# Spline products laid side by side, a softmax by single features, and VectorE transposes in a GNN kernel

**Profiler page.** How to read it: one execution, slowest core, us unless ns; L and a number is a source line. 1 busy time by engine, 2 the same in 40 slices (tenths; PEclk the granted TensorE clock), 3 DMA queues, 4 the chain that set the end, 5 groups by cost and what they waited for, 6 DMA issues and landing times. The chain is left out here.

```text
span 7421.4 us, 40683 instructions
## 1 busy us (share of the span) xinstructions
PE 2718.2 (37%) x8381; PEld 1705.1 (23%) x8381; DVE 4213.2 (57%) x7608; ACT 1431.6 (19%) x2532; POOL 5253.5 (71%) x5117
## 2 busy tenths in 40 slices
PE   0000000045223200378734455666433466566322
PEld 0000000034111100133313333444333233333111
DVE  9999979941444610257648886777677433233111
ACT  0000010011111200277711111211255211111000
POOL 7777778887777777776776664555477677677677
PEclk9999999975555655699967776877655555555555
DMA  2111110123332000112222222323255344333111
GB/s 55 34 25 25 26 22 19 22 87 117 49 50 40 13 23 23 31 39 65 63 41 46 48 46 38 47 46 46 53 103 103 68 65 64 57 64 66 48 48 40
DMA packets 435979, 365.23 MB, mean 49 GB/s; under 512 B 123663, under 2 KB 411956, under 8 KB 435367
## 3 DMA queue, kind: packets, MB, share of 16 engines
q0 software_dynamic: 163392, 77.79, 12.3%
q1 hardware_dynamic: 252780, 256.09, 11.1%
q10 hardware_dynamic: 19578, 28.92, 1.2%
HBM read 206.39 MB, written 158.75 MB: 49 GB/s over the span
## 5 line engine op out<-in xcount | busy, mean ns | idle before, releaser
L900 POOL DMA_INDIRECT c_ring<-tab,QB x784 | 765.1, 976 | 427.1 <-issue 226.1
L900 POOL DMA_INDIRECT g_ring<-tab,QB x784 | 750.0, 957 | 257.5 <-issue 238.3
L900 POOL DMA_INDIRECT l_ring<-in_x_dram,a_own x392 | 532.9, 1359 | 131.1 <-issue 119.2
L1562 PE MATMUL c_psU<-spline,c_hzT 97*128 97x288 f32 x1568 | 543.1, 500 | 34.9 <-DVE c_V L1522 34.8
L900 POOL DMA_INDIRECT c_ring<-nodes,b_other x392 | 386.4, 986 | 235.0 <-issue 115.1
L900 POOL DMA_INDIRECT rows_b<-b_edges,idx_b x392 | 420.6, 1073 | 144.0 <-issue 118.2
L900 POOL DMA_INDIRECT sort_ring<-in_x_dram,sort_raw x392 | 412.1, 1051 | 119.9 <-issue 118.9
L900 POOL DMA_INDIRECT l_ring<-agg_tab,QA x392 | 399.8, 1020 | 131.5 <-issue 119.2
L900 POOL DMA_INDIRECT H<-xe_tab,idx_a x392 | 405.0, 1033 | 122.6 <-issue 118.8
L2164 POOL DMA_INDIRECT out_dram<-out_rowr,out_idxr x392 | 385.1, 982 | 141.3 <-issue 123.1
L1368 POOL DMA_INDIRECT nodes<-l1s_rowr,a_out x392 | 386.4, 986 | 121.5 <-issue 119.1
(11 more groups left out here) (542 smaller groups left out, 8177.4 us busy)
## 6 DMA issues: line engine op xcount, KB each, us to landing
tab<-c_rows SPq DMA_DIRECT2D x147, 128.0 KB, 2.4
nodes<-l_xout ACTq DMA_DIRECT2D x40, 322.3 KB
nodes_x<-nodes SPq DMA_DIRECT2D x50, 257.8 KB
c_din<-dst_lin SPq DMA_DIRECT2D x98, 128.0 KB, 3.1
c_ring<-tab SPq DMA_DIRECT2D x98, 128.0 KB, 3.2
c_ring<-tab,QB POOLq DMA_INDIRECT x784
dst_lin<-c_yd SPq DMA_DIRECT2D x98, 128.0 KB
g_din<-dst_lin SPq DMA_DIRECT2D x98, 128.0 KB, 2.8
```

The lines of the kernel that those rows point to most:

```text
L900: pool.indirect_dma_start(out=ring[:, at + j, :], out_offset=None, in_=table, in_offset=bass.IndirectOffsetOnAxis(ap=idx[:, w:w + 1], axis ...
L1562: ins = pe.matmul(self.psU[i % 2][:, t, 0:288], self.hzT[c % 2][:, (2 * i + t) * P:(2 * i + t + 1) * P], w[:, :, :].rearrange("p j o -> p ...
```

**Old kernel.**

| | us |
|---|---|
| median of 3 runs | 7447.61 (7431.73 to 7447.9) |
| the profiled execution's own time | 7423.24 |
| its span | 7421.4 |

**Computes.**

```python
# layer 0: softmax per destination and feature, sum, then an MLP over all nodes
edge_msg = relu(h[src]) + EPS
alpha = edge_softmax(beta * edge_msg, dst)
x = x + relu(segment_sum(edge_msg * alpha) @ W1 + b1) @ W2 + b2          # 32 -> 64 -> 32
# layer 1: edge MLP with two batch norms, summed to its source
# layer 2: two spline convolutions
msg = sum over s in 0..7 of basis[:, s] * (h @ weight[k])[src, wi[:, s]]  # 27 matrices of 32x32
h = elu(segment_sum(msg, dst) / deg + h @ root + bias)
# layer 3: three rounds of
h = leaky_relu((h + segment_sum(relu(h[src] + edge_attr @ We + be), dst)) @ W[l] + b[l])
```

**Modification.** Four parts. (a) In both spline convolutions the weights are stored so that the nine products of one output lie side by side in PSUM and in `V`; VectorE's sums then read neighbours. For that the weights are loaded into `raw` and copied once in another order. (b) The order of work in c1 and c2: c1's squares go to ScalarE, and the weighing of the chunk before is cut in three and put into the layer norm's waits; in c2 the elu takes one VectorE operation less and two of ScalarE instead of one, the front of chunk c+1 moves ahead of the weighing of c-1, and TensorE alternates turns and products. (c) In l0's softmax every operation takes a single feature and is waited for by itself; six dense operations become 8 (or, over `H`, 32) each. (d) In l0's MLP and in nodes VectorE turns blocks of 32x32 inside each quadrant of partitions, in place of TensorE's turns and the copies out of PSUM; the bias of l0's MLP moves to ScalarE, and its stores are issued one step later.

Cut to its core:

```diff
@@ Weights @@
...
-        diagonal(g.w0b, a["L0_gnn_W2"], 2 * D, D, 2)
+        for i in range(2):
+            for t in range(2):
+                at = i * P + i * 2 * D + t * D
+                loads.append((g.w0b[t * 2 * D:(t + 1) * 2 * D, at:at + D], a["L0_gnn_W2"]))
...
+        for c in range(2):
+            link.inc(v.tensor_copy(g.spline[c][:, :, :].rearrange("p o j -> p j o"), self.raw[c][:, :, :]))
@@ layer0_edges @@
...
-                act.wait_ge(turned, k + 1)
+            def out(k):
+                act.wait_ge(done, k + 1)
                 if k >= 2:
-                    act.wait_ge(made, k - 1)
-                act.copy(aT[k % 2][:, :], psA[k % 2][:, 0:256]).then_inc(flat, 1)
+                act.activation(mlp[k % 2][:, :], psD[k % 2][:, 0:256], ACT.Identity, bias=g.b0out[:, :]).then_inc(biased, 1)
...
-                if 1 <= k <= fills:
-                    store(k - 1)
+                if k:
+                    out(k - 1)
+                if 2 <= k <= fills + 1:
+                    store(k - 2)
+            out(g.NCH - 1)
...
-            def turn(k):
-                if k >= 2:
-                    pe.wait_ge(flat, k - 1)
-                for q in range(2):
-                    at = k * CH + 4 * q
-                    ins = pe.transpose(psA[k % 2][:, q * P:(q + 1) * P], H[:, at:at + 4, :].rearrange("p t f -> p (t f)"), g.ident[:, :])
-                ins.then_inc(turned, 1)
...
-                for q in range(2):
-                    for i in range(2):
-                        o = q * P + i * 64
-                        ins = pe.matmul(psD[k % 2][:, o:o + 64], hT[k % 2][:, i * 256 + q * P:i * 256 + (q + 1) * P], g.w0b[:, :], start=True, stop=True)
+                    pe.wait_ge(biased, k - 1)
+                for i in range(2):
+                    ins = pe.matmul(psD[k % 2][:, 0:256], g.w0b[:, i * P:(i + 1) * P], hT[k % 2][:, i * 256:(i + 1) * 256], start=i == 0, stop=i == 1)
...
+            def each(op, n=F):
+
+                for f in range(n):
+                    link(op(f))
...
-                link(v.tensor_tensor(L[:, :, :], L[:, :, :], M[:, :, :], ALU.subtract))
+                each(lambda f: v.scalar_tensor_tensor(M[:, :, f], pneg[:, :], c.carry[:, f:f + 1], M[:, :, f], ALU.add, ALU.max))
+                each(lambda f: v.tensor_tensor(L[:, :, f], L[:, :, f], M[:, :, f], ALU.subtract))
...
-                link.inc(v.tensor_tensor(Dd[:, 1:W, :], M[:, 0:W - 1, :], M[:, 1:W, :], ALU.subtract))
+                each(lambda f: v.tensor_tensor(Dd[:, 1:W, f], M[:, 0:W - 1, f], M[:, 1:W, f], ALU.subtract))
...
-                link(v.tensor_tensor(Dd[:, :, :], Dd[:, :, :], over(A.same[:, :], 2, F), ALU.mult))
-                for f in range(F):
-                    link.inc(v.tensor_tensor_scan(Pp[:, :, f], Dd[:, :, f], g.zerow[:, :], 1.0, ALU.mult, ALU.add))
-                    link.inc(v.tensor_tensor_scan(M[:, :, f], Dd[:, :, f], L[:, :, f], 0.0, ALU.mult, ALU.add))
-                link(v.tensor_tensor(Nn[:, :, :], L[:, :, :], hs, ALU.mult))
-                for f in range(F):
-                    link.inc(v.tensor_tensor_scan(Nn[:, :, f], Dd[:, :, f], Nn[:, :, f], 0.0, ALU.mult, ALU.add))
-                v.wait_ge(lk, link.n)
+                each(lambda f: v.tensor_tensor(Dd[:, :, f], Dd[:, :, f], A.same[:, :], ALU.mult))
+                each(lambda f: v.tensor_tensor_scan(Pp[:, :, f], Dd[:, :, f], g.zerow[:, :], 1.0, ALU.mult, ALU.add))
+                each(lambda f: v.tensor_tensor_scan(M[:, :, f], Dd[:, :, f], L[:, :, f], 0.0, ALU.mult, ALU.add))
+                each(lambda f: v.tensor_tensor(Nn[:, :, f], L[:, :, f], hs[:, :, f], ALU.mult))
+                each(lambda f: v.tensor_tensor_scan(Nn[:, :, f], Dd[:, :, f], Nn[:, :, f], 0.0, ALU.mult, ALU.add))
...
-                link(v.tensor_tensor(H[:, :, q * F:(q + 1) * F], Nn[:, :, :], M[:, :, :], ALU.mult))
+                each(lambda f: v.tensor_tensor(hs[:, :, f], Nn[:, :, f], M[:, :, f], ALU.mult))
...
+            each(lambda f: v.tensor_tensor(H[:, :, f], H[:, :, f], A.last[:, :], ALU.mult), D)
...
+            def turn(k):
+                if k >= 2:
+                    v.wait_ge(made, k - 1)
+                v.transpose(aT[k % 2][:, :], H[:, k * CH:(k + 1) * CH, :].rearrange("p t f -> p (t f)")).then_inc(turned, 1)
 
             def keep(k):
-                v.wait_ge(done, k + 1)
-                v.tensor_tensor(H[:, k * CH:(k + 1) * CH, :], psD[k % 2][:, 0:256].rearrange("p (t f) -> p t f", f=D),
-                                over(g.b0row[:, :], 1, CH), ALU.add).then_inc(stored, 1)
@@ Spline @@
-            v.tensor_tensor(self.V[n % 3][:, :, :, :], self.psU[i % 2][:, :, 0:288].rearrange("p t (j o) -> p t j o", o=D),
-                            over(self.W01[:, at:at + 2, :], 3, D), ALU.mult).then_inc(self.weighed, 1)
-            v.tensor_reduce(self.seg.into(c)[:, 2 * i:2 * i + 2, :], self.V[n % 3][:, :, :, :].rearrange("p t j o -> p t o j"), AX.X,
-                            ALU.add).then_inc(self.added, 1)
+        v.tensor_tensor(self.V[n % 3][:, :, :, :], self.psU[i % 2][:, :, 0:288].rearrange("p t (o j) -> p t o j", j=9),
+                        over(self.W01[:, at:at + 2, :], 2, D), ALU.mult).then_inc(self.weighed, 1)
...
+        v.tensor_reduce(self.seg.into(c)[:, 2 * i:2 * i + 2, :], self.V[n % 3][:, :, :, :], AX.X, ALU.add).then_inc(self.added, 1)
...
+    def weigh_first(self, v, link, c):
+        self.times(v, c, 0)
+        self.times(v, c, 1)
         self.seg.open(v, link, c)
-        add(0)
-        times(2)
-        add(1)
-        times(3)
-        add(2)
-        add(3)
+        self.add(v, c, 0)
+
+    def weigh_second(self, v, c):
+        self.times(v, c, 2)
@@ conv1_edges @@
...
+                act.wait_ge(centred, c + 1)
+                act.activation(t.sq[:, :, :], t.xc[:, :, :], ACT.Square).then_inc(squared, 1)
...
+                    v.sem_inc(centred, 1)
                     v.sem_inc(read, 1)
-                    link(v.tensor_tensor(t.sq[:, :, :], t.xc[:, :, :], t.xc[:, :, :], ALU.mult))
+                if c:
+                    v.wait_ge(ran, 2 * c)
+                    sp_.weigh_first(v, link, c - 1)
+                if c < g.NCH:
...
-                    v.wait_ge(ran, 2 * c)
-                    sp_.weigh(v, link, c - 1)
+                    sp_.weigh_last(v, link, c - 1)
@@ conv2_edges @@
...
                 sp_.turn(pe, c, 0)
+                if c:
+                    sp_.multiply(pe, c - 1, (2,), g.spline[1])
+                sp_.turn(pe, c, 1)
+                if c:
+                    sp_.multiply(pe, c - 1, (3,), g.spline[1])
                 if c + 2 < g.NCH:
                     turn(c + 2)
-                sp_.turn(pe, c, 1)
-                if c:
-                    sp_.multiply(pe, c - 1, (2, 3), g.spline[1])
...
+                act.activation(e[:, :, :], agg[c % 2][:, :, :], ACT.Relu, scale=-1.0).then_inc(below, 1)
+                act.wait_ge(below, c + 1)
+                act.activation(e[:, :, :], e[:, :, :], ACT.Exp, scale=-1.0).then_inc(exped, 1)
...
+            front(0)
             for c in range(g.NCH + 1):
                 if c < g.NCH:
-                    cols, pd = slice(c * CH, (c + 1) * CH), tn.psD[c % 2][:, :].rearrange("p (t f) -> p t f", f=D)
-                    v.wait_ge(got[c % NR], 16 * CH * (c // NR + 1))
-                    v.wait_ge(mgot[c % NR], 16 * (c // NR + 1))
-                    v.wait_ge(tn.done, c + 1)
-                    link(v.tensor_tensor(agg[:, :, :], pd, ring[c % NR][:, :, :], ALU.add))
-                    v.sem_inc(tn.used, 1)
-                    v.sem_inc(expo, 1)
-                    link(v.tensor_scalar(r[:, :, :], agg[:, :, :], 0.0, -1.0, ALU.max, ALU.add))
-                    v.wait_ge(exped, c + 1)
-                    link(v.scalar_tensor_tensor(S[:, cols, :], e[:, 0:CH, :], 1.0, r[:, 0:CH, :], ALU.min, ALU.add))
-                    if c >= 2:
-                        v.wait_ge(kept[c % 2], 16 * (c // 2))
-                    v.scalar_tensor_tensor(yd[c % 2][:, :, :], e[:, CH:N2, :], 1.0, r[:, CH:N2, :], ALU.min, ALU.add).then_inc(new, 1)
-                    v.wait_ge(new, c + 1)
-                    sp_.widen(v, c, S[:, cols, :])
+                    back(c)
+                if c + 1 < g.NCH:
+                    front(c + 1)
                 if c:
-                    sp_.weigh(v, link, c - 1)
+                    sp_.weigh_first(v, link, c - 1)
+                    sp_.weigh_second(v, c - 1)
+                    sp_.weigh_last(v, link, c - 1)
@@ all_nodes @@
-    PE_N, ACT_N, DVE_N = 11, 14, 12
+    PE_N, ACT_N, DVE_N = 9, 13, 13
...
-                    v.wait_ge(st.by_pe, T + 1)
-                    v.tensor_copy(st.xT[:, :], st.ps[:, :]).then_inc(st.by_dve, 1)
+                    v.wait_ge(st.by_dve, V + 1)
+                    v.transpose(st.xT[:, :], st.xc[:, :, :].rearrange("p t f -> p (t f)")).then_inc(st.by_dve, 1)
...
+                    v.wait_ge(st.by_dve, V + 12)
```

(5 more changed lines are left out.)

154 lines of the change are left out of this document (74 added, 80 removed).

**After the run.** Faster: a run takes 3.1% less time than it did.

Median of 8 runs: 7198.03 us (7192.75 to 7215.44), beside 7430.2 us for the kernel before, also of 8. The ratio is 0.9689 (95% interval 0.9675 to 0.9703): 3.1% faster. The forecast was 7228 us. The profiled execution took 7202.06 us, with a span of 7200.2; the sum in the prediction had 7204 and 7202. It comes that close by luck: two of its terms were wrong by 31 us each, one each way, and c2's, 11 us too small a gain, made up for three small ones the other way. The profiles show it stage by stage. A stage is counted from GpSimd's first operation in it to its first in the next.

A forecast was written before the change was run, and what follows sets the result against it. Bounds: GpSimd in nodes and l0, VectorE in c1, a VectorE-TensorE chain in c2. 7421.4 + 97 - 136 - 182 + 0 + 2 = 7202 us span, 7204 time; 24 us added for the median gives 7228, 8-in-10 range 7130 to 7330.

The forecast's parts named there:

- two of its terms: The terms for l0, forecast 97 us longer, and for nodes, forecast 0.
- c2's: Term for stage c2: 182 us less, bounded by -201 at GpSimd's need of 10.2 us a chunk.
- c1 and c2: Spline stages: c1 136 us less, to 640 us; c2 182 us less, to 560 us, at 10.6 us a chunk.
- The granted clock in c2: Sign to look for in c2: TensorE's granted clock near 0.9, where it was 0.76 before.
- rival 3: In c2, TensorE becomes the bound at its lower clock: 96 us more, 7324 us; chance 0.13.
- Rival 2: Sums in c1 and c2 don't get cheaper: 30 and 29 us more, 7287 us; chance 0.08.
- Part (c)'s chain: VectorE's chain in l0 grows by 134 us: 32 for waits, 85 for dense operations, 17 for `H` times `last`.
- the dense operations' replacements: In l0, each single-feature operation replacing a dense one was taken at 0.918 us, 0.96 with its wait.
- the waits: In l0, waiting for 160 scans and 128 carries one by one costs 0.12 and 0.10 us each, +32 us.
- The slack in l0: GpSimd ends l0 with VectorE's chain 37 us ahead, so 134 us more chain makes l0 97 us longer.
- The MLP loop: l0's loop behind the scans is set by DMA round trips loading `xin`: 0, bounds -10 and +5 us.
- nodes: Everything removed in nodes is beside GpSimd's 688 us: 0, at the most -32 us.

The follow-up runs named there:

- experiment 8: Changed kernel with the products strided again, so parts (b), (c) and (d) without (a): 7296.08 us, ratio 0.9801.
- experiment 2: Changed kernel with l0's softmax as before, the new MLP loop kept: 7132.79 us, ratio 0.9589.
- experiment 3: Changed kernel with both the old softmax and the old nodes: 7099.87 us, ratio 0.9545.
- experiment 10: Kernel of experiment 3 with l1s's scans and carries over `H` waited for one by one: 7093.21 us, ratio 0.9554.
- experiment 1: Changed kernel with the stage nodes as before, all else kept: 7180.59 us, ratio 0.9652.
- experiment 6: Changed kernel with SP storing GpSimd's ring one round earlier in nodes: 7172.78 us, ratio 0.9637.
- experiment 7: Changed kernel with only the output in nodes turned by TensorE and copied by ScalarE again: 7181.4 us (one run).
- experiment 5: Changed kernel with l0's single-feature operations waited for once per group, not one by one: 7156.1 us, ratio 0.9611.
- experiment 9: Kernel of experiment 3 with only l0's tail over `H` by single features, each waited for: 7084.62 us, ratio 0.9534.
- experiment 11: Experiments 9 and 10 together, plus the ring's earlier stores in nodes on the old rounds: 7056.55 us, ratio 0.9499.

**Why the prediction held, and where it did not.**

**c1 and c2** went as worked out. Measured: a sum of neighbours 0.745 us (taken 0.76), c1 642.4 us (640) and set by GpSimd from its first gather to its last (600 us against 599), c2 549.6 (560) with a chunk of 10.35 us (10.6). The granted clock in c2 was 0.81, not near 0.9. Here two chunks of c2 after, TensorE's same four products at a granted clock of 1.00 (2.4 GHz) and then of 0.50 (1.2 GHz), and what the slower ones did:

```profile
4823.84 1.21 PE L1557 MATMUL c_psU<-spline,c_hzT 97*128 97x288 f32 x4 [1.12 <-DVE c_V L1512]
...
4832.88 2.26 PE L1557 MATMUL c_psU<-spline,c_hzT 97*128 97x288 f32 x4 [1.12 <-DVE c_V L1512]
...
4835.17 0.76 DVE L1512 TENSOR_TENSOR c_V<-c_psU,W 128x576 f32<-128x576 f32 x1 [1.02 <-PE c_psU L1557]
```

The slow level costs VectorE a wait of a microsecond in that chunk, and GpSimd's pace hid it: rival 3 was there as a mechanism and did not decide. Rival 2 did not happen, but its price was too low: experiment 8 makes it 91 us and not 59. c1 lost 14 us where 30 were set, and c2 77 where 29 were: its chunk has no slack.

**Part (c)'s chain**, +134 us, is what the profile shows. Two smaller errors in it cancelled: the dense operations' replacements cost a little less (0.86 to 0.92 us against 0.918), the waits a little more (0.14 against 0.10 to 0.12).

**The slack in l0 failed**: "the chain before was 37 us ahead of GpSimd". It compared the end of the last gather with the end of SP's write. What has to be compared is when either lets the next stage begin: 12.3 us after GpSimd's last gather (1872.3), and 17.9 us after the write's issue (1806.6 + 17.9 = 1824.5). The slack was 47.8.

**The MLP loop failed**: taken at 0, bounds -10 and +5, measured -20. The reason given for the lower bound, that "the loads get quicker once GpSimd has finished", had no row behind it, and the trace of the kernel after has them no quicker then (5.74 us a step against 5.38 before). What made the loop quicker stays open: with the old softmax the same loop took 252 to 259 us (experiments 2, 3 and 10), with the new one 234 to 242 (the kernel after, 1, 6, 7 and 8), and with half of part (c) 238 to 246 (5, 9 and 11). The term was mis-sized; l0 is then 134 - 20 - 48 = +66 and not +97.

**nodes failed**, in mechanism and sign: "everything removed is beside GpSimd's 688 us: 0, and at the most -32". Two things were missed. The new transposes were costed as "copies of the same size", but the copies of the output had been ScalarE's and now stand in series on VectorE between two rounds (experiment 7). And the cover was no cover: GpSimd's ring is emptied by stores that SP issues behind the rounds' output stores (experiment 6). The row that said so was the wait of 21.4 us for `x2d_lin`, two waits with a place in the rounds, in a stage that was thought to be GpSimd's own; most of the 32 us between 688 and 720 was this wait, and they were read as room for gain only.

The two failures of l0 (31 us too much) and nodes (31 us too little) cancelled to within a microsecond. That was luck. That the time lies 30 us below the forecast of 7228 is another matter: the forecast added 24 us, by which the profiled execution of the kernel before lay below the median of 3 runs (7447.6). Of 8 runs that median is 7430.2, 17 us less; and the profiled execution of the kernel after lies 4 us above its median.
